# A node pass that loads x and the normed rows apart, in place of a table of their sum

### Which function is being tuned?

```python
h = jnp.maximum(_layernorm(x, axis=-1), 0.0)
x = x + _L0_gnn_ref(h, edge_index, edge_attr_16, batch0, ...)   # inside: residual = h; ...; return x2 + residual
h = jnp.maximum(_layernorm(x, axis=-1), 0.0)
x = x + _L1_gnn_ref(h, edge_index, edge_attr_64, u, batch0, ...)
```

### What was edited?

Table_xt is gone. The base neither loads `x` nor adds nor stores; its loads of `h` no longer wait for the add. The node pass of the last program loads `x` in place of table_xt, and `h` (table_x0) as a fourth load, into two new buffers. For each block of its base product TensorE adds `h` into the same PSUM bank by a second matmul with the identity. VectorE's work there stays as it was.

```diff
-        for n in ("DY", "XT", "XA", "MEAN"):
+        for n in ("DY", "XA", "MEAN"):
...
-        @block.sync
-        def _(sp):
-            for s in range(NSUP + 1):
...
-                sp.dma_start(XX[k][0:p, 0:t, :], rows(a["x"], s)).then_inc(fetched[k], 16)
-                if s:
-                    sp.wait_ge(joined, s)
-                    sp.dma_start(rows(m["XT"], s - 1), XX[1 - k][:, :, :]).then_inc(kept[1 - k], 16)
...
-                if later(i):
-                    act.wait_ge(joined, 2 * i + k - 1)
...
-                dve.wait_ge(loaded[k], 16 * i + 16)
-                dve.wait_ge(fetched[k], 16 * i + 16)
-                nc.vector.tensor_tensor(XX[k][0:p, 0:t, :], XX[k][0:p, 0:t, :], X[k][0:p, 0:t, :], ALU.add).then_inc(joined, 1)
...
-    XD, T1, DY = [bufs(n, 2, P, SUP, C) for n in ("node_sum", "node_second", "node_change")]
+    XD, T0, T1, DY = [bufs(n, 2, P, SUP, C) for n in ("node_sum", "node_first", "node_second", "node_change")]
...
-                for to, table in ((XD, m["XT"]), (DY, m["DY"]), (T1, m["T"][1])):
+                for to, table in ((XD, a["x"]), (DY, m["DY"]), (T0, m["T"][0]), (T1, m["T"][1])):
...
-                    last = nc.tensor.matmul(base_bank[:, j * P:(j + 1) * P], HC[u % 2][:, j * P:(j + 1) * P], m["wmean"][:, :],
-                                            start=True, stop=True)
+                    two = T0[s % 2][:, q * SUB + 2 * j:q * SUB + 2 * j + 2, :].rearrange("p t c -> p (t c)")
+                    nc.tensor.matmul(base_bank[:, j * P:(j + 1) * P], HC[u % 2][:, j * P:(j + 1) * P], m["wmean"][:, :],
+                                     start=True, stop=False, skip_group_check=True)
+                    last = nc.tensor.matmul(base_bank[:, j * P:(j + 1) * P], m["ident"][:, :], two, start=False, stop=True,
+                                            skip_group_check=True)
...
-                pe.wait_ge(n_loaded[s % 2], 48 * (s // 2 + 1))
+                pe.wait_ge(n_loaded[s % 2], 64 * (s // 2 + 1))
...
-                dve.wait_ge(n_loaded[k], 48 * (s // 2 + 1))
+                dve.wait_ge(n_loaded[k], 64 * (s // 2 + 1))
```

More of the change, by code:

```diff
@@ L762, in gat_base @@
         HC = [ctx.enter_context(nc.sbuf_tensor(f"{stage}_hidden{k}", [P, SUB // 2 * P], F32)) for k in range(4)]
-        XX = [ctx.enter_context(nc.sbuf_tensor(f"{stage}_sums{k}", [P, SUP, C], F32)) for k in range(2)]
         loaded, stored = pair(held, nc, stage, "loaded"), pair(held, nc, stage, "stored")
-        fetched, kept = pair(held, nc, stage, "fetched"), pair(held, nc, stage, "kept")
-        turned, hidden, mixed, out, joined, upright, counted = sems(
-            held, nc, stage, "turned", "hidden", "mixed", "out", "joined", "upright", "counted")
+        turned, hidden, mixed, out, upright, counted = sems(held, nc, stage, "turned", "hidden", "mixed", "out", "upright", "counted")
         AB = m["AB"]
@@ L776, in before @@
             return u - ring if u >= ring else u % ring + (USES - 1 - u % ring) // ring * ring - USES
[L778 to L781, removed]
-        @block.sync
-        def _(sp):
-            for s in range(NSUP + 1):
-                (p, t), k = ((TAIL, 1) if s == NSUP else (P, SUP)), s % 2
-                if s >= 2:
-                    sp.wait_ge(kept[k], 16 * (s // 2))
-                sp.dma_start(XX[k][0:p, 0:t, :], rows(a["x"], s)).then_inc(fetched[k], 16)
-                if s:
-                    sp.wait_ge(joined, s)
-                    sp.dma_start(rows(m["XT"], s - 1), XX[1 - k][:, :, :]).then_inc(kept[1 - k], 16)
[L793 to L796, removed]
         @block.tensor
@@ L897, in step @@
             def step(i, k, tail=False):
-                p, t = (TAIL, 1) if tail else (P, SUP)
-                dve.wait_ge(loaded[k], 16 * i + 16)
-                dve.wait_ge(fetched[k], 16 * i + 16)
-                nc.vector.tensor_tensor(XX[k][0:p, 0:t, :], XX[k][0:p, 0:t, :], X[k][0:p, 0:t, :], ALU.add).then_inc(joined, 1)
                 if later(i):
@@ L1735, in node_turns @@
                 if s == NSUP:
-                    last = nc.tensor.matmul(base_bank[0:TAIL, 0:C], HC[u % 2][0:C, 0:TAIL], m["wmean"][0:C, 0:C], start=True, stop=True)
+                    nc.tensor.matmul(base_bank[0:TAIL, 0:C], HC[u % 2][0:C, 0:TAIL], m["wmean"][0:C, 0:C], start=True, stop=False,
+                                     skip_group_check=True)
+                    last = nc.tensor.matmul(base_bank[0:TAIL, 0:C], m["ident"][0:TAIL, 0:TAIL], T0[s % 2][0:TAIL, 0, :],
+                                            start=False, stop=True, skip_group_check=True)
                 for j in range(0 if s == NSUP else SUB // 2):
-                    last = nc.tensor.matmul(base_bank[:, j * P:(j + 1) * P], HC[u % 2][:, j * P:(j + 1) * P], m["wmean"][:, :],
-                                            start=True, stop=True)
+                    two = T0[s % 2][:, q * SUB + 2 * j:q * SUB + 2 * j + 2, :].rearrange("p t c -> p (t c)")
+                    nc.tensor.matmul(base_bank[:, j * P:(j + 1) * P], HC[u % 2][:, j * P:(j + 1) * P], m["wmean"][:, :],
+                                     start=True, stop=False, skip_group_check=True)
+                    last = nc.tensor.matmul(base_bank[:, j * P:(j + 1) * P], m["ident"][:, :], two, start=False, stop=True,
+                                            skip_group_check=True)
                 last.then_inc(n_mixed, 1)
             if first_slot(u) == slot:
-                pe.wait_ge(n_loaded[s % 2], 48 * (s // 2 + 1))
+                pe.wait_ge(n_loaded[s % 2], 64 * (s // 2 + 1))
                 if u:
```

### What does the profiler show before the change?

One profiled execution on the slowest core, in us unless ns is written; L12 is line 12 of the kernel. 1 busy time (PEld: TensorE's weight loads), 2 busy tenths in 40 slices (PEclk: granted clock), 3 DMA queues, 4 the chain that ended last, 5 costly groups with the idle time before them and its releaser, 6 DMA issues. The chain is left out here.

```text
span 2447.6 us, 25811 instructions
## 1 busy us (share of the span) xinstructions
PE 1633.2 (67%) x6675; PEld 842.2 (34%) x6675; DVE 1622.5 (66%) x2535; ACT 846.1 (35%) x1414; POOL 1551.0 (63%) x1461
## 2 busy tenths in 40 slices
PE   2415868888928999278885599863566657665346
PEld 2304652222203333122221244331333336554245
DVE  7944668999966777355664655543776766654487
ACT  3401326666610000078884000002454533432015
POOL 7757777777605777677770277775777737777201
PEclk8657988999968999689998699976788876775579
DMA  5557983333415454133331366524656533522578
GB/s 208 197 99 255 357 304 95 111 107 109 103 37 161 148 156 142 20 86 97 97 95 58 123 207 188 174 90 159 210 173 207 143 139 138 186 73 69 235 280 330
DMA packets 202659, 377.35 MB, mean 154 GB/s; under 512 B 61475, under 2 KB 117803, under 8 KB 202399
## 3 DMA queue, kind: packets, MB, share of 16 engines
q1 hardware_dynamic: 130270, 271.59, 32.3%
q0 software_dynamic: 46704, 52.62, 8.9%
q10 hardware_dynamic: 25552, 51.63, 6.3%
HBM read 242.86 MB, written 138.60 MB: 156 GB/s over the span
## 5 line engine op out<-in xcount | busy, mean ns | idle before, releaser
L1609 POOL DMA_INDIRECT table_dy<-gv_out,sidx x200 | 196.5, 983 | 167.5 <-DVE gv_out L1542 105.9
L1609 POOL DMA_INDIRECT table_x<-gv_out,sidx x200 | 196.5, 983 | 156.2 <-ACT gv_out L1591 100.0
L1609 POOL DMA_INDIRECT table_mean<-en_out,sidx x200 | 230.1, 1150 | 95.8 <-issue 59.1
L1857 POOL DMA_INDIRECT en_changes<-table_dy,gidx x200 | 227.1, 1136 | 76.7 <-issue 60.9
L933 POOL DMA_INDIRECT edge_channels<-in_x,gidx x200 | 200.5, 1003 | 75.8 <-issue 70.1
L960 POOL DMA_INDIRECT gs_rows<-table_x,gidx x200 | 202.3, 1011 | 71.9 <-issue 61.1
L933 POOL DMA_INDIRECT edge_channels<-table_x,gidx x200 | 199.4, 997 | 61.0 <-issue 61.0
L1477 PE MATMUL bank<-gv_weighted,wout 128*64 128x512 f32 x400 | 210.4, 652 | 27.5 <-DVE gv_weighted L1518 27.5
L1093 PE MATMUL bank<-gl_difference,wedge 80*128 80x512 f32 x400 | 202.6, 630 | 0.0
L1779 ACT ACTIVATE en_node_hidden<-bank,AB 128x384 f32<-128x384 f32 x66 | 43.9, 665 | 429.3 <-PE bank L1749 424.7
L1085 PE MATMUL bank<-gl_destination,wself 64*128 64x512 f32 x200 | 118.3, 674 | 83.3 <-DVE gl_self L1235 77.1
(11 more groups left out here) (285 smaller groups left out, 3948.9 us busy)
## 6 DMA issues: line engine op xcount, KB each, us to landing
gv_alpha<-alpha_row SPq DMA_DIRECT2D x400, 128.0 KB
h_sum<-in_x SPq DMA_DIRECT2D x13, 960.0 KB, 4.8
table_x<-h_out ACTq DMA_DIRECT2D x13, 960.0 KB, 3.7
gb_sums<-in_x SPq DMA_DIRECT2D x13, 960.0 KB, 7.2
gb_rows<-table_x ACTq DMA_DIRECT2D x13, 960.0 KB, 6.6
table_xt<-gb_sums SPq DMA_DIRECT2D x13, 960.0 KB, 8.2
table_x<-gb_next ACTq DMA_DIRECT2D x13, 960.0 KB, 10.9
en_node_sum<-table_xt SPq DMA_DIRECT2D x13, 960.0 KB, 5.2
```

The lines of the kernel that those rows point to most:

```text
L1609: pool.indirect_dma_start(table[:, :], bass.IndirectOffsetOnAxis(ap=m["sidx"][:, t:t + 1], axis=0), OE[k][:, j, :], None, bounds_check=N - ...
L1857: pool.indirect_dma_start(G[p % RING][:, j, :], None, m["DY"][:, :], bass.IndirectOffsetOnAxis(ap=m["gidx"][:, t, 0:1], axis=0)).then_inc( ...
```

### What were the times without the change?

| what | before |
|---|---|
| time, median of 3 | 2443.21 us |
| profiled execution, its own time | 2449.43 us |
| profiled execution, span | 2447.6 us |
| PE busy / DVE busy / POOL busy | 1633.2 / 1622.5 / 1551.0 us |
| GpSimd gathers of the first layer, 400 (L933) | 200.5 + 199.4 us busy, first at 133.6, last at 659.3 us |
| loads of x in the base (L789), 13 of 960 KB | issued from 185.7 us on |
| adds of x and h in the base (L901), 14 | 2142 ns median, 207.7 to 356.5 us |
| stores of the sum (L792, L794), 14 | issued from 209.9 to 356.7 us |
| base product of the last program (L1738), 390 records | 83.5 us busy, mean 370 ns of one |
| node loads of the last program (L1713) | issued from 1669.6 to 2168.3 us |

### What was predicted before the run?

The prediction took the base to be bound by transfers, but the pace of the gathers to be what counts. 2443 less 16 to 20, plus 1 to 3, gave about 2427 us, 8 times in 10 between 2417 and 2440.

### What happened to the run time?

Faster: a run takes 1.1% less time than it did.

The kernel became faster: 2418.03 us, median of 4 runs (2413.13 to 2421.34), against 2443.44 us (4 runs, 2443.12 to 2447.02). The ratio is 0.9888 with a 95% interval of 0.9869 to 0.9907, so 27 us of 2443 (23 to 32).

The account below looks back on a forecast made before the run.

Parts of the forecast that it names:

- The base is bound by its transfers and ends 20 to 40 us earlier: Base: DMA engines 86% busy in its 177 us; with half the traffic and 13 adds gone, it ends 20 to 40 us earlier.
- the next bound: Base: once half the traffic and the adds are gone, TensorE's 123 us of work set its length.
- The adds slow the gathers, and their going ends the gathers 16 us earlier: Base: a gather beside an add takes 2.30 us, its neighbour 0.94; without the adds the gathers end about 16 us earlier.
- What counts is therefore the pace of the gathers: Base and logits: GpSimd gathers until 660 us and the logits can't finish before the last chunks land; 16 to 20 us gained.
- a head start worth 4 us: Logits: starting earlier, they follow the gathers closely, which may give 4 us more.
- The stages between only shift: Stages after the logits, up to the last program: they only move in time; no size of their own.
- The last program costs 1 to 3 us: Last program: 195 matmuls and 13 loads more, while GpSimd keeps the pace; 1 to 3 us are charged.
- the added work falls into idle time: Last program: TensorE is busy for 97 of 150 us and GpSimd keeps the pace, so most added work is hidden.
- Neither cost that was named: Last program: a later first load and a longer hand-off between the two edge passes, together 1 to 3 us.
- the 83 us: Last program: TensorE time of the 195 added matmuls, about 83 us by the present product.
- The way to a slower kernel: Last program: added product lengthens the TensorE and VectorE loop by over 1 us a unit; about 2468 us, slower chance 0.06.

### Why the prediction missed by a little

**The main cause.** The logits stage had two limits that lay close together, and the change moved both. The base pass, which was held by its transfers, lost half of them, and the logits started 27 us earlier; the adds went, and the gathers that feed the logits ended 18 us earlier. Moving one alone gave no gain clear of noise: with the adds alone left out the kernel took 2453.34 us, with the traffic alone left out 2443.19 us, both against 2445.32 us. With the whole base changed and the last program as before it took 2421.5 us against 2445.32 us: 22 us of the gain of 27 (by the ratio) are there. The added matmuls in the last program gave about 6 us more, where a cost had been forecast.

**The base is bound by its transfers and ends 20 to 40 us earlier: right.** Its DMA engines were 86% busy at 314 GB/s before and 59% at 198 GB/s after; it ended 27 us earlier (25 us on the average of all profiles with either base), 4.6 us of it at its start (first transpose at 203.2 us in place of 207.8; with the loads of x and the stores left out and the adds kept it came at 202.9 us). From then on TensorE, forecast as the next bound, was busy for 114 of 132 us.

**The adds slow the gathers, and their going ends the gathers 16 us earlier: right.** They ended 17.6 us earlier. In the trace before, 13 gathers in the base took 1.96 to 2.86 us, each beside one of the 13 long adds; after, no gather took over 1.46 us.

**"What counts is therefore the pace of the gathers": this step failed as a mechanism.** It took the gathers, which end last before the logits do, for the one thing that the logits wait for, and counted the base's earlier end as a head start worth 4 us. With the adds alone left out, the gathers ended at 641.1 us in place of 659.3, yet the logits turned their last chunk at 673.5 us in place of 672.5, and the kernel took 2453.34 us against 2445.32. Before the change the logits ran at their own pace from the end of the base, with VectorE busy for 277 of 298 us, and the gathers lay just ahead of them: in four profiles with the old base the last chunk was turned 7.0 to 13.2 us after its gather was issued, 1 to 7 us more than the 6.1 us of a kernel that the gathers do stop. In the profile before, no matmul that turns a chunk waited for a gather after 372 us. The 16 us of the gathers and the 27 us of the base are not terms to choose from but two limits of one stage; the gain is what both allow. With the traffic left out and the adds kept, the logits started 28 us earlier and were stopped at 666.9 us, 6.1 us after the last gather, and the kernel gained 2 us (a gain of 5 to a loss of 1). With both gone they ended at 647.8 us, again 6.1 us after the last gather. In size the term held better than in mechanism: 16 to 20 us were forecast, and it was 22 us by the time of the base alone (17 to 27) and 20 us on the average of the profiles (25 us between the two kernels' own). That is in part luck: the gathers set the end only once the base no longer did.

**The stages between only shift: right.** The lead was 25 us at the end of the logits and 26 us at the start of the last program.

**The last program costs 1 to 3 us: this step failed by its sign, and it is the larger part of the miss.** That the added work falls into idle time held, and the fourth load alone was free (2441.43 against 2442.24 us). Neither cost that was named appeared: the first load came 26 us earlier, like the stages before it, and from the last gather to the first scatter it was 35.8 us in place of 36.2. But with the matmuls alone added, the kernel took 2437.52 us against 2442.24, 6 us less (4 to 9), and with the whole last program changed and the base as before 2438.24 against 2445.32, also 6 us less (3 to 8). Nor did the matmuls cost TensorE the 83 us taken from what the present product cost. Its groups in the two edge passes (count; busy us, mean ns of one; idle time before them), before:

```profile
L1738 PE MATMUL bank<-wmean,en_node_hidden 128*128 128x128 f32 x390 | 83.5, 370 | 59.1 <-DVE en_node_sum L1820 58.3 <-ACT en_node_hidden L1779 0.8
...
L1760 PE MATMUL bank<-en_node_normed,w1h 128*128 128x384 f32 x132 | 73.4, 648 | 0.8 <-ACT en_node_z L1787 0.8
```

After:

```profile
L1713 PE MATMUL bank<-wmean,en_node_hidden 128*128 128x128 f32 x390 | 97.9, 340 | 46.1 <-DVE en_node_sum L1797 45.3 <-ACT en_node_hidden L1756 0.8
L1715 PE MATMUL bank<-en_node_first,ident 128*128 128x128 f32 x390 | 91.3, 323 | 0.0
...
L1737 PE MATMUL bank<-en_node_normed,w1h 128*128 128x384 f32 x132 | 63.4, 567 | 0.8 <-ACT en_node_z L1764 0.8
```

TensorE's busy time in the two passes grew by only 17.6 and 3.1 us, for two reasons. The product's records and the added ones overlap: counted once, they take 129 us together, 47 more than the product's 82 before. And the other matmuls there got shorter, from 284 to 258 us, while the granted clock rose from 0.80 and 0.65 to 0.85 and 0.71. What made the gain of 6 us is not shown; the higher clock comes only with the added matmuls, and is the likeliest cause. The Trainium skill, "TensorE: Matmul & The Clock Gate", section "Part 1: The HAM clock gate", says that the clock follows how busy the engine has been; the windows agree, with 0.80 without the matmuls and 0.86 with them.

**The way to a slower kernel did not come.** That the loop of TensorE and VectorE gets longer was seen only in little: VectorE waited for the added product 6 times, 6.0 us in all.

The range ended at 2417 us and the time by the ratio is 2416 us: two terms were off on the same side, by about 8 us in the last program (a cost of 2, a gain of 6) and about 4 us in the base and the logits (18 forecast, 22 by the time).

### What carries over to other kernels?

Where a stage follows two others, find out which of them it waits for by the waits of its first instruction, chunk by chunk, not by which one ends last; here two limits lay 1 to 7 us apart, and both had to move before either's gain was seen. Before sizing a step by one profile of each kernel, look at other profiles that share the code of that step: here the same stage ended anywhere from 664.2 to 672.5 us. A matmul added to a TensorE with idle time is not priced by what its neighbours take now: look at the granted clock and at how the records overlap, since it may cost little. Work moved from VectorE to TensorE can shorten the indirect transfers that GpSimd issues beside it, but that counts only where these are what the next stage waits for.

### What did the runs show of the hardware?

In the base, a long add of two SBUF operands on VectorE holds up the GpSimd gather that begins during it until the add is over. The timeline of the kernel before (start, length in us):

```profile
290.44 2.14 DVE L901 TENSOR_TENSOR gb_sums<-gb_sums,gb_rows 128x1920 f32<-128x1920 f32 x1
290.55 2.86 POOL L933 DMA_INDIRECT edge_channels<-in_x,gidx  x1 [0.30 <-issue]
```

In the kernel before, the add at 220.19 us ended at 222.33 and the gather that began at 221.00 ended at 223.15; the add at 290.44 ended at 292.58 and the gather that began at 290.55, almost with it, ended at 293.41. In both the gather ends 0.82 or 0.83 us after the add (0.81 to 0.83 us in all 13), however early it began, while a gather that has nothing beside it takes 0.94 us. A gather that had begun 0.58 us before an add (207.16 us) was not stretched. The Trainium skill, "SBUF — State Buffer", section "SBUF: two separate sides", describes an exclusive lock on a shared port pair, taken among others by a VectorE instruction with two SBUF inputs against a GpSimd one that reads SBUF; the trace agrees, with 13 of 13 long adds.

Leaving work out made the kernel slower (the adds, by 9 us), and adding work made it faster (195 matmuls, by 6 us). The mean record of the same 128x128 product took 370 ns before, where the granted clock was 0.80 and 0.65 in its two passes, and 340 ns after, where it was 0.85 and 0.71 (the median fell further, from 421 to 275 ns).
